# All window groups of a deformable convolution transposed on TensorE, in place of odd row pairs copied by DMA

## The chip, the cores and the metric
The kernel runs on 1 core of one Trainium2 chip. The metric is device time of one execution in microseconds. TensorE does matmuls and transposes into PSUM, VectorE and ScalarE read PSUM and write SBUF, GpSimd does elementwise work, and SP (SyncE) issues most transfers.

## The reference
Two layers over x of shape (8, 64, 16, 16), each behind a group norm and added to its input:
```python
x = x + _L0_conv_ref(_gn(x), W_qkv, b_qkv, W1, b1, W2, b2, Wp, bp)   # local 3x3 attention with 8 heads, with a gate
x = x + _L1_conv_ref(_gn(x), w_om, b_om, w_dcn)
# second layer:
om = conv3x3(x, w_om) + b_om                      # 108 channels: offsets dy, dx and a mask, 4 groups x 9 taps
v = bilinear samples of x at (h + ki - 1 + dy, w + kj - 1 + dx), per group and tap, times sigmoid(mask)
out = relu(einsum('ogck,bgckhw->bohw', w_dcn, v))
```

## The kernel before
The channels of two images lie on the 128 partitions (half 0: images 0 to 3, half 1: images 4 to 7), so there are four image slots j = 0 to 3. The first 59 us are the attention layer, which the change does not touch. Then the second layer starts: a 3x3 convolution in five pieces (`convolve`, L1151) makes offsets and masks, and the main loop (`sampling`, L1335 on TensorE, L945 on VectorE, L622 on ScalarE, L474 on GpSimd) runs over t = 9 i + m, image i = 0 to 7 and step m = 0 to 8, one step per tap. The order of work is written out by hand: tables say at which (i, m) each extra piece is done, each engine's queue is in order, and semaphores tie them.

In a step TensorE spreads the y weights of the next tap (`spread_y`, L1231), every second step the x weights (`select_x`), and VectorE multiplies the two into `smp_prod` (`multiply`, L888). At steps 6, 7, 8 and at 0, 2, 3 of the next image TensorE multiplies these with windows of the input (`block_of_products`, L1286; matmul at L1267). VectorE weighs them with the mask (`values`, L904); at step 5 of the next image TensorE makes the output channels (`final`, L1300), and VectorE reads them at step 6 (`accumulate`, L917).

A window is a pair of image rows, laid out with its pixels on the partitions. It comes about so: `stage` (L842, VectorE) spreads one image slot over the four groups into a buffer, `windows` (L1167, TensorE) transposes four row pairs into one PSUM bank, a "group", and `window_out` copies the bank to `xs` (L586 on ScalarE for even groups, L883 on VectorE for odd ones). `windows_out` (L1181) is TensorE's wait for that copy. A slot has 9 pairs that begin at an even row and 8 that begin at an odd row. Before, only the 36 even pairs are transposed (9 groups). The odd pairs are put together from halves of the even ones by eight SBUF to SBUF transfers on SP's queue (`odd_pairs`, L364, issued at L370 and L371), for slot 0 behind offset piece 1 and for slots 1 to 3 behind piece 2; TensorE waits for them at step 6 of images 0 to 3 (L1355).

`PAIRS_AT` says at which (i, m) a group is transposed and in which bank: groups 0 and 1 ahead of the loop, 2 to 7 at image 0, steps 0 to 5, in bank 4, group 8 at image 1, step 2, in bank 6. Bank 4 is also written by the first and last products, bank 6 by the middle ones and by `final`, so these wait for the copies. VectorE takes its copy one step after the transposes. `STAGE_AT` puts the staging of slots 1, 2 and 3 at steps 0, 1 and 3 of image 0.

Of the kernel before, what the change touches and what calls it, by code (L numbers as in the profile page):

```python
# [5 lines left out]
B, C, H, W = 8, 64, 16, 16  # L6
HW = H * W
HALVES = 2
J = B // HALVES
# [46 lines left out]

EVENS, ODDS = 9, 8  # L60
INNER = [(j, 0, m) for j in range(J) for m in range(1, EVENS + 1)] + [(j, 1, m) for j in range(J) for m in range(1, ODDS + 1)]
EDGE = [(j, odd, m) for j in range(J) for odd, m in ((0, 0), (0, 10), (1, 0), (1, 9))]
PAIRROWS = INNER + EDGE
SLOT = {w: n for n, w in enumerate(PAIRROWS)}
GROUPS = {True: J * EVENS // 4, False: len(PAIRROWS) // 4}
YW, YP = [HW, 2 * HW, 2 * HW], [0, 1, 3]
MSLOT = 3 * BANK + 3 * HW

# [5 lines left out]
PIECES = [(0, 0, HW), (0, HW, BANK), (1, 0, BANK), (2, 0, BANK), (3, 0, BANK)]  # L74
PIECE_OF = {0: 0, 1: 1, 2: 2, 4: 3, 6: 4}
CONV_BANK = [4, 0, 6, 6, 4]
PAIRS_AT = {(0, m): (2 + m, 4) for m in range(6)} | {(1, 2): (8, 6)}
PARTS_AT = {(0, m + 1): (2, m) for m in range(5)} | {(1, m + 2): (3, m) for m in range(5)} | {(4, m): (4, m) for m in range(5)}
STAGE_AT = {(0, 0): 1, (0, 1): 2, (0, 3): 3}
LAST_CONV = 3  # L80
FAR = 5
CHUNK, VALS, SLICES = 3, 3, 6
# [25 lines left out]
def bass_local_attention_then_deformable_conv(nc, x, cf, wom, sel16, rows16, out):  # L108
# [8 lines left out]
    with ExitStack() as ctx:  # L117
# [179 lines left out]
        s_byrows = sem("s_byrows")  # L297
        s_staged, s_ybias, s_shiftbias = sem("s_staged"), sem("s_ybias"), sem("s_shiftbias")
        s_tr, s_xsa, s_xsd = sem("s_tr"), sem("s_xsa"), sem("s_xsd")
        s_odd = [sem(f"s_odd{j}") for j in range(J)]  # L300
        s_mb, s_mask = sem("s_mb"), sem("s_mask")
        s_sely, s_absy, s_hiy, s_uy, s_loy = (sem(n) for n in ("s_sely", "s_absy", "s_hiy", "s_uy", "s_loy"))
        s_uy0 = sem("s_uy0")
# [8 lines left out]
               s_mb: SLICES * len(CONV), s_mask: SLICES * len(CONV), s_tr: groups(None), s_xsa: (groups(None) + 1) // 2,  # L312
               s_xsd: groups(None) // 2}

        FEWER = {s_tr: 12, s_xsa: 6, s_xsd: 6}

        def reach(eng, signal, n, it):

# [22 lines left out]
        @block.sync  # L341
        def _(sp):
            for c in range(2):
                sp.dma_start(xin[:, c * BANK:(c + 1) * BANK], x[:, c * BANK:(c + 1) * BANK]).then_inc(s_x[c], 16)
            sp.dma_start(bcast[:, 2 * DG * P:], sel16["bcast"][:, 3 * DG * P:]).then_inc(s_bcast, 16)
            sp.dma_start(womt[:, :], wom).then_inc(s_wom, 16)
            sp.dma_start(selx[:, :].bitcast(u16), sel16["selx"]).then_inc(s_selxd, 16)
            sp.dma_start(bcast[:, 0:2 * DG * P], sel16["bcast"][:, DG * P:3 * DG * P]).then_inc(s_byd, 16)
            sp.dma_start(sely[:, :].bitcast(u16), sel16["sely"]).then_inc(s_sel, 16)
            for k in range(3):  # L350
                for a in range(2):
                    sp.dma_start(selm[:, k * P + a * C:k * P + (a + 1) * C].bitcast(u16).rearrange("p (d c) -> p d c", d=DG),
                                 mask_columns(sel16["selm"], 3 * a + k)).then_inc(s_sel, 16)
                sp.dma_start(selm[:, 3 * P + k * C:3 * P + (k + 1) * C].bitcast(u16).rearrange("p (d c) -> p d c", d=DG),
                             mask_columns(sel16["selm"], 6 + k)).then_inc(s_sel, 16)
            for k in "xym":
                sp.dma_start(stack[k][STACK:STACK + 2, :].bitcast(u16), rows16["x" if k == "x" else "y"]).then_inc(s_rows, 16)

            sp.wait_ge(s_x2, 2)
            for h in range(HALVES):  # L360
                sp.dma_start(x2seq[:, :].rearrange("c (j h n) -> c j h n", j=J, h=HALVES)[:, :, h, :],
                             images(x2)[h * C:(h + 1) * C]).then_inc(s_x2seq, 16)

            def odd_pairs(j):  # L364

                last = EVENS * (j + 1) - 1
                sp.wait_ge(s_xsa, last // 8 + 1)
                sp.wait_ge(s_xsd, (last // 4 + 1) // 2)
                to = (J * EVENS + j * ODDS) * P
                sp.dma_start(xs[0:C, to:to + ODDS * P], xs[C:P, j * EVENS * P:(j * EVENS + ODDS) * P]).then_inc(s_odd[j], 16)  # L370
                sp.dma_start(xs[C:P, to:to + ODDS * P], xs[0:C, (j * EVENS + 1) * P:EVENS * (j + 1) * P]).then_inc(s_odd[j], 16)  # L371

            for p, piece in enumerate(PIECES):
                for i in range(3):
                    sp.wait_ge(s_parts, 3 * p + i + 1)
                    sp.dma_start(*sent("y", piece, i)).then_inc(s_stack["y"][p], 16)
                for i in range(3):
                    if p:
                        sp.dma_start(*sent("x", piece, i)).then_inc(s_stack["x"][p], 16)
                for i in range(3):  # L380
                    if p:
                        whole = (piece[0], 0, BANK)
                        sp.dma_start(*sent("m", whole, i)).then_inc(s_stack["m"][p], 16)
                if p == 1:
                    odd_pairs(0)
                if p == 2:
                    for j in range(1, J):
                        odd_pairs(j)
            for i in range(B):
                sp.wait_ge(s_y, i + 1)  # L390
                sp.dma_start(in_order(out, i), result[:, i * HW:(i + 1) * HW]).then_inc(s_out, 16)
            sp.wait_ge(s_out, 16 * B)
            sp.wait_ge(s_choice, 1)
            passes = sp.value_load(choice[0:1, 0:1], min_val=1, max_val=SHIFTS)
            with sp.If(passes > 1):
                for i in range(B):
                    sp.wait_ge(s_y, B + i + 1)
                    sp.dma_start(in_order(out, i), result[:, i * HW:(i + 1) * HW]).then_inc(s_out, 16)
                sp.wait_ge(s_out, 2 * 16 * B)
# [94 lines left out]
        def _(act):  # L494
# [150 lines left out]
            window_out(0, 0, 2)  # L645
            distance_y(0, 1, 0)
            hat_x(1, 0)
            distance_y(0, 2, 0)
            offsets(2)
            sampling(0)  # L650
# [15 lines left out]
        def _(dve):  # L666
# [278 lines left out]
            def sampling(it):  # L945
                for t in range(T):
                    i, m = divmod(t, STEPS)
                    multiply(t, it)
                    if m == 8:
                        values(i, 0, it)  # L950
                    if m == 1 and i:
                        values(i - 1, 1, it)
                    if m == 4 and i:
                        values(i - 1, 2, it)
                    if m == FINAL + 1 and i:
                        accumulate(i - 1, it)
                        if isinstance(it, int):
                            finish(i - 1, 1)
                    if isinstance(it, int):
                        if (i, m - 1) in PAIRS_AT:  # L960
                            g, src = PAIRS_AT[i, m - 1]
                            if g % 2:
                                window_out(g, it, src)
                        if (i, m) in PARTS_AT:
                            offset_part(*PARTS_AT[i, m])
                        if (i, m) in STAGE_AT:
                            stage(STAGE_AT[i, m])
                        if (i, m) == (FAR - 1, 8):
                            dve.wait_ge(s_amaxed, len(PIECES))
                            nc.vector.tensor_reduce(amax[:, len(PIECES):], amax[:, 0:len(PIECES)], AX.X,  # L970
                                                    ALU.max).then_inc(s_amax, 1)
                        if (i, m) == (FAR, 4):
                            farthest()
# [37 lines left out]
        def _(pe):  # L1011
# [323 lines left out]
            def sampling(it):  # L1335
                for t in range(T):
# [8 lines left out]
                        nc.tensor.matmul(bank(6)[0:1, 0:OM], amax[:, len(PIECES):], ident[0:OM, 0:OM], start=True,  # L1345
                                         stop=True).then_inc(s_amaxT, 1)
                    if m in BLOCKS:
                        if i == 0 and m == 6 and isinstance(it, int):
                            windows_out(7, it)
                        if i == 0 and m == 8 and isinstance(it, int):  # L1350
                            pe.wait_ge(s_omraw, 4)
                        if (i, m) == (LAST_CONV, 6) and isinstance(it, int):
                            pe.wait_ge(s_omraw, 5)
                        if i < J and m == 6 and isinstance(it, int):
                            pe.wait_ge(s_odd[i], 16 * 2)  # L1355
                        block_of_products(i, *BLOCKS[m], it)
                        if (i, m) == (B - 1, 8):
                            block_of_products(i, *LATE[0], it)
# [16 lines left out]
                        spread_mask(*MASKS[i][m], it)  # L1375
                    if (i, m) in PAIRS_AT and isinstance(it, int):
                        g, dst = PAIRS_AT[i, m]
                        if i == 0:
                            windows_out(g - 1, it)
                        else:  # L1380
                            pe.wait_ge(s_vals, VALS * (i - 1) + 2)
                        if g in (2, 4, 6):
                            pe.wait_ge(s_staged, g // 2 + 1)
                        windows(g, it, dst)
                    if m == FINAL and i:
                        if i == 1 and isinstance(it, int):
                            windows_out(8, it)
                        if i == FAR and isinstance(it, int):
                            pe.wait_ge(s_choice, 1)
                        final(i - 1, it)  # L1390
# [22 lines left out]
            select_x(1, 0)  # L1413
            pe.wait_ge(s_omraw, 2)
            spread_y(0, 0)
            pe.wait_ge(s_absy, 2)
            select_y(0, 2, 0)
            convolve(2, 4)
# [128 lines left out]
```

## Time and profile before
| what | value |
|---|---|
| median of 3 runs (lowest, highest) | 198.66 us (198.6, 199.01) |
| the profiled execution's own time, its span | 199.01 us, 196.9 us |
| mean granted TensorE clock | 0.997 of 2.4 GHz |
| busy: TensorE matmul, VectorE, ScalarE, GpSimd | 175.6, 158.0, 103.9, 86.3 us |
| transposes of windows (L1178) | 36 |
| window copies: ScalarE (L589), VectorE (L886) | 5, 4 |

The span runs from the first to the last instruction. A group of rows names an engine, a line, an operation with out<-in, and in brackets how long the engine stood idle just before and what it waited for. TensorE has two rows, PE for matmuls and PEld for its weight loads, which overlap. SPq is SP's queue of transfers.

### The profile page before, as it was taken

Reading aid. Unit: us, or ns where it says so; the run is one execution under the profiler, and the core shown is the slowest. Engines: PE = TensorE matmul, PEld = TensorE weight load, DVE = VectorE, ACT = ScalarE, POOL = GpSimd, SP = SyncE. Lnnn points to the kernel's source line nnn. Section 1 sums busy time; section 2 is a strip of 40 time slices with the busy share of each in tenths; the row PEclk is TensorE's granted clock in tenths of the full one; section 3 lists DMA queues with packets and bytes.
Section 4 is the critical chain, followed back from the end, with each engine's and each line's share of the span. In section 5 each row is a group of like instructions: output and inputs, shape, how many; then the busy total and the mean of one; then the engine's idle time right before and its main releaser. Section 6 shows DMA issues by size and latency. Waiting matters only on the chain.

```text
span 196.9 us, 4523 instructions
## 1 busy us (share of the span) xinstructions
PE 175.6 (89%) x1774; PEld 123.8 (63%) x1774; DVE 158.0 (80%) x264; ACT 103.9 (53%) x195; POOL 86.3 (44%) x103
## 2 busy tenths in 40 slices
PE   0299996997979998999997999999889999999990
PEld 0224963653337545457686999648667788998880
DVE  0899958996559799984989998618999898999932
ACT  1136228610003795559856878537837868777000
POOL 8334983568020349504614527402733626636000
PEclk9999999999999999999999999999999999999998
DMA  6940000000040012216351000000012100000000
GB/s 187 346 39 3 3 0 0 3 0 0 0 107 3 26 35 49 82 33 153 86 123 52 4 3 0 3 0 0 12 30 59 28 3 17 3 17 2 20 0 22
DMA packets 9140, 7.65 MB, mean 39 GB/s; under 512 B 5015, under 2 KB 7589, under 8 KB 9113
## 3 DMA queue, kind: packets, MB, share of 16 engines
q1 hardware_dynamic: 8729, 6.35, 12.8%
q10 hardware_dynamic: 288, 0.89, 1.4%
q8 instruction: 16, 0.26, 0.6%
q14 instruction: 11, 0.09, 0.1%
q0 software_dynamic: 96, 0.06, 0.1%
HBM read 2.82 MB, written 0.52 MB: 17 GB/s over the span
## 4 chain that ended last, share of the span: by engine, by line
PE 69%; DVE 13%; ACT 7%; issue 4%; DMA 3%; POOL 1%; SPq 0%; DVEq 0%
PE ps L1267 19%; PE ps L1241 11%; PE ps L1161 10%; PE ps L1057 4%; DVE smp_prod L790 3%; DMA x_parts<-in_x 3%; PE ps L1226 3%; PE ps L1094 3%; PE ps L1309 3%; PE ps L1315 3%; PE ps L1040 3%; PE ps L1025 2%; DVE smp_prod L901 2%; PE ps L1212 2%; PE ps L1178 2%
## 5 line engine op out<-in xcount | busy, mean ns | idle before, releaser
L901 DVE TENSOR_TENSOR smp_prod<-ps,hx_selx 128x768 f32<-128x768 f32 x72 | 67.0, 952 | 7.3 <-PE ps L1241 6.3
L1267 PE MATMUL ps<-smp_prod,windows_attention 128*64 128x192 f32 (+2 forms) x512 | 54.5, 336 | 0.1
L1267 PEld LDWEIGHTS ps<-smp_prod,windows_attention 128*64 128x64 f32 x512 | 38.9, 136 | 5.1 <-DVE windows_attention L886 0.4
L1241 PE MATMUL ps<-haty,by_rows 128*64 128x256 f16 x432 | 38.8, 274 | 2.4 <-DVE smp_prod L901 2.2
L465 POOL TENSOR_SCALAR disty<-disty 64x512 f32<-64x512 f32 (+1 forms) x23 | 12.8, 557 | 58.8 <-ACT haty L610 58.7
L1241 PEld LDWEIGHTS ps<-haty,by_rows 128*64 128x64 f16 x432 | 26.5, 109 | 7.5 <-DVE smp_prod L901 3.9
L618 ACT ACTIVATE hx_selx<-ps 128x512 f32<-128x512 f32 x36 | 21.3, 592 | 16.5 <-PE ps L1226 16.5
L472 POOL TENSOR_TENSOR haty<-disty,haty 64x512 f16<-64x512 f32 (+1 forms) x23 | 24.0, 1046 | 1.9
L1161 PE MATMUL ps<-conv_staged 128*108 128x512 f32 (+1 forms) x60 | 23.3, 521 | 0.7 <-ACT x_parts L582 0.6
L620 ACT ACTIVATE hx_selx<-hx_selx 128x512 f32<-128x512 f32 x36 | 22.7, 631 | 1.1
L915 DVE TENSOR_TENSOR vals_attw<-ps,windows_attention 128x384 f32<-128x384 f32 x24 | 13.3, 553 | 5.8 <-PE ps L1267 3.2
L605 ACT ACTIVATE disty<-ps 128x512 f32<-128x512 f32 (+1 forms) x24 | 12.5, 520 | 8.8 <-PE ps L1212 8.1
L468 POOL TENSOR_SCALAR disty<-disty 64x512 f32<-64x512 f32 (+1 forms) x23 | 15.7, 684 | 1.9
L1226 PE MATMUL ps<-stack_x,selx 110*64 110x256 bf16 x144 | 15.9, 272 | 0.0
L1161 PEld LDWEIGHTS ps<-conv_staged 128*108 128x108 f32 x60 | 9.5, 172 | 8.1 <-issue 5.8
L610 ACT ACTIVATE haty<-disty 128x512 f16<-128x512 f32 (+1 forms) x24 | 13.4, 559 | 0.8
L596 ACT COPY windows_attention<-ps 128x512 f32<-128x512 f32 (+1 forms) x24 | 11.2, 468 | 4.7 <-PE ps L1195 2.7
L582 ACT ACTIVATE x_parts<-ps,kept 108x256 f32<-108x256 f32 (+1 forms) x3 | 1.6, 540 | 22.1 <-PE ps L1161 22.1
L436 POOL TENSOR_TENSOR smp_prod<-smp_prod 128x1024 f32<-128x1024 f32 x4 | 9.4, 2361 | 6.0 <-DVE smp_prod L790 6.0
L1094 PE MATMUL ps<-smp_prod,kept 128*128 128x512 f32 x20 | 9.6, 611 | 1.6 <-POOL smp_prod L436 1.6
L790 DVE TENSOR_TENSOR smp_prod<-ps,windows_attention 128x1024 f32<-128x1024 f32 x9 | 10.5, 1212 | 0.1
L1226 PEld LDWEIGHTS ps<-stack_x,selx 110*64 110x64 bf16 x144 | 9.9, 110 | 0.0
(140 smaller groups left out, 262.5 us busy)
## 6 DMA issues: line engine op xcount, KB each, us to landing
windows_attention<-windows_attention SPq DMA_DIRECT2D x8, 256.0 KB, 3.8
x_parts<-in_x SPq DMA_DIRECT2D x2, 256.0 KB, 5.3
bcast<-in_bcast SPq DMA_DIRECT2D x2, 256.0 KB, 6.6
x2seq<-x_parts SPq DMA_DIRECT2D x2, 256.0 KB, 3.8
out<-x_parts SPq DMA_DIRECT2D x8, 64.0 KB, 2.3
vals_attw<-in_cf ACTq DMA_DIRECT2D x1, 480.0 KB, 5.9
stack_m<-x_parts SPq DMA_DIRECT2D x12, 36.0 KB
kept<-in_cf ACTq DMA_DIRECT2D x1, 390.5 KB, 4.4
```

Source lines behind the costliest of these rows:

```text
L468: nc.gpsimd.tensor_scalar(d, d, -1.0, 1.0, ALU.add, ALU.mult).then_inc(s_uy, 1)
L472: nc.gpsimd.tensor_tensor(hi, d, hi, ALU.add).then_inc(s_loy, 1)
L610: nc.scalar.activation(haty[i % 2][:, YP[e] * HW:YP[e] * HW + w], d, ACT.Relu, bias=1.0, scale=-1.0).then_inc(s_hiy, 1)
L618: nc.scalar.activation(h, bank(5), ACT.Abs).then_inc(s_absx, 1)
L620: nc.scalar.activation(h, h, ACT.Relu, bias=1.0, scale=-1.0).then_inc(s_hatx, 1)
L790: nc.vector.tensor_tensor(grid(prod[:, t * N:(t + 1) * N]), grid(bank(PB[pos % 3], 2)), shifted(vpad, t), ALU.mult).then_inc(s_pv, 1)
L901: nc.vector.tensor_tensor(pairs, rows, cols.unsqueeze(1).to_broadcast([P, QUARTERS, HW]), ALU.mult).then_inc(s_mult, 1)
L1094: ins = nc.tensor.matmul(bank(2 + c), ident, prod[:, t * N + c * BANK:][:, 0:BANK], start=(t == 0), stop=(t == 6))
L1161: ins = nc.tensor.matmul(bank(CONV_BANK[p])[0:OM, lo:hi], womt[:, k * OM:(k + 1) * OM], shifted(dup[h], 3 * ky + 2 * single)[:, j:j + (hi ...
L1226: ins = nc.tensor.matmul(bank(5)[h * C:(h + 1) * C, k * HW:(k + 1) * HW], selx[:, tap * P + h * C:tap * P + (h + 1) * C], stack["x"][:, i ...
L1241: ins = nc.tensor.matmul(ps[h * C:(h + 1) * C, at:at + HW], by_matrix(a, QUARTERS - 1 - k)[:, h * C:(h + 1) * C], haty[i % 2][:, p * HW:(p ...
L1267: return nc.tensor.matmul(dst[:, at:at + strips * 3 * SP].rearrange("p (s k n) -> p s k n", k=3, n=SP), rows, sampled(i, ki, m, first, str ...
```

## The change
All 68 row pairs are transposed on TensorE. They are ordered by slot, so slot j has its 17 pairs in a row; there are 17 groups, copied to SBUF by ScalarE (9) and VectorE (8). The transfers of the odd pairs, their semaphores and TensorE's wait for them go. Groups 0 to 2 are transposed ahead of the loop (2 in bank 4, behind the first y spreading; its copy on ScalarE stands behind that engine's second x weights), groups 3 to 8 at image 0 steps 0 to 5, groups 9, 10 and 11 at image 1 steps 2, 3 and 5, groups 12, 13 and 14 at image 2 steps 2, 3 and 5, groups 15 and 16 at image 3 steps 2 and 3. Those at steps 2 and 3 use bank 6, those at step 5 bank 4. The staging of slots 2 and 3 moves to steps 2 and 7 of image 0. VectorE copies an odd group of bank 4 in images 1 to 3 in the same step, the others one step later.

```diff
-EVENS, ODDS = 9, 8
-INNER = [(j, 0, m) for j in range(J) for m in range(1, EVENS + 1)] + [(j, 1, m) for j in range(J) for m in range(1, ODDS + 1)]
+INNER = [(j, odd, m) for j in range(J) for odd in range(2) for m in range(1, 10 - odd)]
-GROUPS = {True: J * EVENS // 4, False: len(PAIRROWS) // 4}
+GROUPS = {True: len(INNER) // 4, False: len(PAIRROWS) // 4}
-PAIRS_AT = {(0, m): (2 + m, 4) for m in range(6)} | {(1, 2): (8, 6)}
+EARLY = 3
+PAIRS_AT = {(0, m): (EARLY + m, 4) for m in range(6)} | {
+    (1, 2): (9, 6), (1, 3): (10, 6), (1, 5): (11, 4), (2, 2): (12, 6), (2, 3): (13, 6), (2, 5): (14, 4),
+    (3, 2): (15, 6), (3, 3): (16, 6)}
-STAGE_AT = {(0, 0): 1, (0, 1): 2, (0, 3): 3}
+STAGE_AT = {(0, 0): 1, (0, 2): 2, (0, 7): 3}
...
-            def odd_pairs(j):
-
-                last = EVENS * (j + 1) - 1
-                sp.wait_ge(s_xsa, last // 8 + 1)
-                sp.wait_ge(s_xsd, (last // 4 + 1) // 2)
-                to = (J * EVENS + j * ODDS) * P
-                sp.dma_start(xs[0:C, to:to + ODDS * P], xs[C:P, j * EVENS * P:(j * EVENS + ODDS) * P]).then_inc(s_odd[j], 16)
-                sp.dma_start(xs[C:P, to:to + ODDS * P], xs[0:C, (j * EVENS + 1) * P:EVENS * (j + 1) * P]).then_inc(s_odd[j], 16)
...
             hat_x(1, 0)
+            window_out(2, 0, 4)
             distance_y(0, 2, 0)
...
-                        if (i, m - 1) in PAIRS_AT:
-                            g, src = PAIRS_AT[i, m - 1]
-                            if g % 2:
+                        for at in (m - 1, m):
+                            g, src = PAIRS_AT.get((i, at), (0, 0))
+                            if g % 2 and (at == m) == (i > 0 and src == 4):
                                 window_out(g, it, src)
...
-                        if i == 0 and m == 6 and isinstance(it, int):
-                            windows_out(7, it)
+                        if i < 3 and m == 6 and isinstance(it, int):
+                            windows_out(8 + 3 * i, it)
...
-                        if i < J and m == 6 and isinstance(it, int):
-                            pe.wait_ge(s_odd[i], 16 * 2)
...
-                        if i == 0:
+                        if i == 0 or m == 3:
                             windows_out(g - 1, it)
                         else:
-                            pe.wait_ge(s_vals, VALS * (i - 1) + 2)
-                        if g in (2, 4, 6):
-                            pe.wait_ge(s_staged, g // 2 + 1)
+                            pe.wait_ge(s_vals, VALS * (i - 1) + (2 if m == 2 else 3))
+                        if g in (4, 8, 12):
+                            pe.wait_ge(s_staged, {4: 2, 8: 3, 12: 4}[g])
                         windows(g, it, dst)
                     if m == FINAL and i:
-                        if i == 1 and isinstance(it, int):
-                            windows_out(8, it)
+                        if i in (1, 2, 3) and isinstance(it, int):
+                            windows_out(7 + 3 * i, it)
...
             spread_y(0, 0)
+            windows(2, 0, 4)
             pe.wait_ge(s_absy, 2)
```

## Rows read from the trace of the kernel before

**Rows 1.** The page's first part: busy us, share of the span, instructions.
```profile
PE 175.6 (89%) x1774; PEld 123.8 (63%) x1774; DVE 158.0 (80%) x264; ACT 103.9 (53%) x195; POOL 86.3 (44%) x103
```

**Rows 2.** Images 0, 1, 2, 3: length, busy PE, PEld, DVE, ACT, POOL; clock, DMA share.
```profile
73.00:92.90 19.90, 19.23 (x165) 10.91 (x166) 15.88 (x20) 13.61 (x26) 9.95 (x11) 1.00 0.28 71
92.90:106.00 13.10, 11.92 (x154) 9.01 (x148) 12.12 (x20) 10.45 (x21) 5.67 (x9) 1.00 0.41 103
106.00:118.80 12.80, 12.72 (x185) 11.72 (x187) 12.14 (x18) 9.47 (x19) 5.53 (x9) 1.00 0.05 12
118.80:137.00 18.20, 18.10 (x190) 13.13 (x187) 11.04 (x16) 11.58 (x21) 6.43 (x10) 1.00 0.00 1
```

**Rows 3.** Whom TensorE waited for, 73 to 137 us: total, times, longest.
```profile
PE ps L1241 <- DVE smp_prod L901: 1.0, 1, 1.0
...
PEld ps L1178 <- ACT windows_attention L589: 0.5, 2, 0.3
PEld ps L1267 <- DVE windows_attention L886: 0.4, 1, 0.4
```

**Rows 4.** Timeline (start, us, engine): odd-pair transfers, image 1's first products; time to landing.
```profile
90.35 0.59 SPq L371 DMA_DIRECT2D windows_attention<-windows_attention  x1
...
98.70 0.60 SPq L371 DMA_DIRECT2D windows_attention<-windows_attention  x1
...
102.09 1.03 PE L1267 MATMUL ps<-smp_prod,windows_attention 128*64 128x192 f32 x8
...
DMA to landing us min/median/max: 3.7/3.8/4.7
```

**Rows 5.** Timeline: one group of transposes in image 1 and what follows.
```profile
96.75 0.66 PE L1178 MATMUL ps<-kept,x_parts 128*128 128x128 f32 x4
...
97.33 0.25 PEld L1241 LDWEIGHTS ps<-haty,by_rows 128*64 128x64 f16 x6 [0.17 <-issue]
```

**Rows 6.** The two lines of window copies: duration ns min/median/max.
```profile
L589 ACT COPY windows_attention<-ps x5: 567/568/586, 69.6 to 97.6; 128x512 f32<-128x512 f32 x5
...
L886 DVE COPY windows_attention<-ps x4: 675/678/692, 70.1 to 87.4; 128x512 f32<-128x512 f32 x4
```

**Rows 7.** Timeline: ScalarE ahead of the first convolution step of the loop.
```profile
71.34 0.58 ACT L618 ACTIVATE hx_selx<-ps 128x512 f32<-128x512 f32 x1
...
73.64 0.67 ACT L582 ACTIVATE x_parts<-ps,kept 108x512 f32<-108x512 f32 x1
...
74.36 1.11 PE L1161 MATMUL ps<-conv_staged 128*108 128x512 f32 x2 [0.56 <-ACT x_parts L582]
```

**Rows 8.** Timeline of image 0: VectorE at steps 2 and 3, TensorE's group.
```profile
78.50 0.88 DVE L865 TENSOR_TENSOR x_parts<-x_parts 108x512 f32<-108x512 f32 x1
...
79.41 0.96 DVE L901 TENSOR_TENSOR smp_prod<-ps,hx_selx 128x768 f32<-128x768 f32 x1
80.29 0.42 DVE L867 CAST x_parts<-x_parts 108x512 bf16<-108x512 f32 x1
80.74 1.60 DVE L847 TENSOR_TENSOR x_parts<-tall,own_group 128x1152 f32<-128x1152 f32 x1
...
81.67 0.60 PE L1178 MATMUL ps<-kept,windows_attention 128*128 128x128 f32 x4
```

**Rows 9.** Timeline of image 1: VectorE, and TensorE's wait behind it.
```profile
99.73 0.56 DVE L915 TENSOR_TENSOR vals_attw<-ps,windows_attention 128x384 f32<-128x384 f32 x1 [0.74 <-ACT windows_attention L596]
...
103.00 0.41 DVE L923 COPY x_parts<-ps 64x256 f32<-64x256 f32 x1
...
106.08 0.52 PE L1241 MATMUL ps<-haty,by_rows 128*64 128x256 f16 x6 [1.00 <-DVE smp_prod L901]
```

**Rows 10.** Timeline of image 3: the values, the last convolution, VectorE behind it.
```profile
125.01 0.56 DVE L915 TENSOR_TENSOR vals_attw<-ps,windows_attention 128x384 f32<-128x384 f32 x1 [0.23 <-PE ps L1267]
...
125.62 0.26 PEld L1161 LDWEIGHTS ps<-conv_staged 128*108 128x108 f32 x2 [0.37 <-DVE vals_attw L915]
...
129.80 0.96 DVE L901 TENSOR_TENSOR smp_prod<-ps,hx_selx 128x768 f32<-128x768 f32 x1 [3.27 <-PE ps L1241]
```

More of the change, by code:

```diff
@@ L299, in bass_local_attention_then_deformable_conv @@
         s_tr, s_xsa, s_xsd = sem("s_tr"), sem("s_xsa"), sem("s_xsd")
-        s_odd = [sem(f"s_odd{j}") for j in range(J)]
         s_mb, s_mask = sem("s_mb"), sem("s_mask")
@@ L313, in bass_local_attention_then_deformable_conv @@
                s_xsd: groups(None) // 2}
-        FEWER = {s_tr: 12, s_xsa: 6, s_xsd: 6}
+        FEWER = {s_tr: 4, s_xsa: 2, s_xsd: 2}
         def reach(eng, signal, n, it):
@@ L383, in _ @@
                         sp.dma_start(*sent("m", whole, i)).then_inc(s_stack["m"][p], 16)
[L384 to L388, printed above, removed]
             for i in range(B):
```

## The prediction
> **What bounds the kernel now.** I first read the engine totals of the page: TensorE is busy 89% of the span, VectorE 80% [rows 1]. Totals don't say which of the two sets the pace where the change acts, so I next cut the span into the stretches of the loop: the stretch ahead of it, image 0, image 1, image 2, image 3 [rows 2]. The reader is to see that TensorE leaves 0.67 us of 19.90 in image 0, 1.18 of 13.10 in image 1, 0.08 of 12.80 in image 2 and 0.10 of 18.20 in image 3, while VectorE leaves 4.02, 0.98, 0.66 and 7.16. TensorE is therefore the bound in images 0, 2 and 3; in image 1 the two engines take turns. The list of who TensorE waited for between 73 and 137 us says whom it meets: a wait of 1.0 us for VectorE's multiply (its weight load beside it is the same stop), two waits for a window copy of ScalarE, 0.5 us together [rows 3]. None of its waits in that list is for a transfer.
>
> **What goes away.** Eight transfers of 256 KB on SP's queue, two for each of four image slots, and TensorE's wait for them ahead of the first products of images 0 to 3. The pair that image 1 needs is issued at 90.35 and the last pair at 98.70; a transfer of that line lands after 3.7 to 4.7 us, so by 95.1 and 103.4 [rows 4]. Image 1's first products start at 102.09, image 3 begins at 118.80 [rows 2]. Both waits are met about 7 us or more before they are asked, and their removal is worth 0. The transfers lie on SP, which no engine is queued behind except for the pieces of offsets: those of the fourth piece start earlier without the odd pairs, but they serve image 4, whose first y distances are asked for inside image 3. Worth 0 as well.
>
> **What comes.** The groups of four transposes rise from 9 to 17, so 8 groups with 32 transposes on TensorE, 4 copies on ScalarE and 4 on VectorE. One group inside the loop today (image 1) starts at 96.75 and TensorE's next instruction, the weight load for the y spreading, starts at 97.33 [rows 5]: 0.58 us, call it 0.59 with the matmul behind it. The copies take 0.57 us on ScalarE and 0.68 us on VectorE [rows 6]. The Trainium skill, "TensorE: Matmul & The Clock Gate", Part 4: PE-mode transpose, gives about 275 ns for a transpose in a kernel's context; charged one after the other the 32 would be 8.8 us by that page (an estimate), where the group in the row needs 0.58 us for four, so 4.7 us for 32, and the row decides.
>
> By place, each against the profiled time of 199.01 us (span 196.9, and 2.1 around it):
>
> Ahead of the loop: one group more (group 2). TensorE has to fit 0.59 us in where it waits for ScalarE anyway. ScalarE does not: its records from 71.34 to 74.3 stand back to back (x distance and hat, y distance and hat, offsets), and TensorE's first convolution step of the loop waits for the end of that row, at 74.36 [rows 7]. Group 2's copy stands in the middle of it, so +0.57. Bounds: 0 (if another row of ScalarE moves) and 0.95 (the transposes with their 0.26 us of issue gap, and 0.1).
>
> Image 0 has six groups before and after, but their copies swap engines: ahead group 2 at step 0 was ScalarE's, now group 3 at step 0 is VectorE's. VectorE has to wait for it before it can do the offset pieces and its second multiply, since its queue is in order. Then comes staging, moved from steps 1 and 3 to steps 2 and 7: it now stands between the second half of a piece and the fourth multiply, the one at 79.41 [rows 8]. I add VectorE up: the convolution step at 74.36 shifts to 74.93 and takes 1.11 [rows 7], group 3's transposes 0.6, so its copy ends at 76.65 + 0.68 = 77.3; piece cast 0.42, third multiply 0.96, piece 0.88, staging 1.60, fourth multiply 0.96, copy of group 5 0.68 [rows 8] end at 82.8, 0.04 us of gap between each 83.0. TensorE wants that bank for the next group at 81.67 before [rows 8], 82.25 after the first +0.57. So it waits some 0.7 us, my value for image 0. Bounds: -0.9 (all window waits of rows 3 and 0.4 ahead of the first products gone, because 1.60 us of staging now follows those products) and +1.3.
>
> Image 1 has three groups in place of one, and TensorE has room for 1.18 of the two extra groups' 1.17. VectorE gets two copies. Group 9's falls in front of an idle of 0.74 us, where it waits for a mask; group 11's falls in front of a chain that has no idle until TensorE stands waiting at 106.08 for its multiply [rows 9]. So 0.68 us from VectorE. TensorE's two groups also push the final products, which end near 102.0 and whose reader on VectorE starts at 103.00; 1.2 later they are slightly past VectorE's own delay of 0.7. I take +0.9. Bounds: 0 and 2 x 0.59 + 2 x 0.68 = 2.5.
>
> Image 2 has three new groups and TensorE 0.08 us of room: 3 x 0.59 - 0.08 = +1.7. Bounds: 0.7 (one copy on VectorE alone, the transposes between other work) and 2.3 (0.17 us of issue gap at each, as in rows 5).
>
> Image 3 has two new groups, 1.18 us. TensorE stands 0.37 us before the last convolution, for the values of VectorE, which gets one copy of 0.68 in front of them; the convolution that follows is on TensorE alone, VectorE idles 3.27 us for it [rows 10]. TensorE's own delay less the 0.37 is 0.81, VectorE's delay is 0.68; the later of the two counts, and 0.1 for their being out of step: +0.9. Bounds: 0.6 and 1.9.
>
> From image 4 on the instructions are the same, and I see nothing there that would make up for a late start. Sum: 0.57 + 0.7 + 0.9 + 1.7 + 0.9 = +4.8 us, 203.8 us beside the profiled 199.01. The median of the runs (198.66) is 0.35 lower, so 203.5 is my number. The bounds add up to 0.4 and 9.0; all at one end at once is unlikely.
>
> **Rivals.**
> *VectorE alone pays.* The transposes fit into gaps that the modelled matmul ends hide, and only four copies of 0.68 us count: +2.7, 201.4. For it: VectorE is at 12.12 of 13.10 and 12.14 of 12.80 us in images 1 and 2. Against it: the chain of the end runs through TensorE all through image 2, and rows 5 show a group moving the next instruction by its full length.
>
> *Transposes and copies in series.* Groups 9/10, 12/13 and 15/16 share one bank, one step apart, and the final products wait for the second of each. If each of these six waits cost the whole copy, 3 x 0.57 + 3 x 0.68 = 3.75 us come on top: 207.3. Against it: in image 0, where all groups share a bank too, TensorE's waits for such copies were 0.5 and 0.4 us over seven groups, because a step of other work lies between. The Trainium skill, "Perfetto Trace Analysis", Optimizing Tensor Performance, asks for independent groups of matmuls to rotate through different PSUM banks so that a copy overlaps the next group; by that rule this change, which sets the pairs in one bank, would end here. Half of it, 205.4, is the price if only the later ones of a pair wait.
>
> *Faster, by staging that leaves image 0's front.* If VectorE rather than TensorE held image 0, moving 1.60 us of staging behind the first products would give back the 0.9 us of waits, and this is the gain only if each transposed group hides under TensorE's issue gaps: 199.01 - 0.9, that is 197.8 in the median. The point from which it decides is the price of a group: below 0.11 us (0.9 over 8). Rows 5 show 0.58.
>
> *The change does nothing to the time.* The same cover with no relief, 198.7: it needs the 8 groups and 4 copies all under waits, and image 2 has 0.08 us of them.
>
> **Chances.** Forecast 0.66; VectorE alone 0.15; series 0.13; faster 0.03; nothing 0.03. The predicted time is the forecast's, 203.5. The range takes in most of the two neighbours: from 200.9, below VectorE alone, to 206.2, past half of the series. A measurement of this kernel tells a difference of about 0.2% from none: faster by more 0.03, within 0.03, slower 0.94.
>
> **What would show it.** In the changed profile the transposes' line has 68 matmuls, the SP rows for the odd pairs are gone, the copies number 9 and 8. Image 2's stretch is longer by 1.7 us with TensorE still full; image 3's by 0.9; TensorE waits for the copy of group 5 in image 0; VectorE's row from the values of image 0 to 106 is 0.7 to 1.2 us longer; from image 4 on the stretches are equal. I am wrong in the main step if image 2 grows by under 1 us, or if waits for window copies sum to over 2 us; wrong on the transfers if some stretch gets shorter.

## The result: 203.86 us, 2.5% slower

The changed kernel takes 203.86 us (median of 4 runs, 203.82 to 203.88) against 198.77 us for the kernel before (4 runs, 198.60 to 199.01): a ratio of 1.0252, 95% interval 1.0235 to 1.0269. The forecast was 203.5, with a range of 200.9 to 206.2.

The first part of the page of the changed kernel, to be held against [rows 1], and the first of its transfer queues (packets, MB, share of 16 engines):

```profile
PE 180.4 (89%) x1806; PEld 125.7 (62%) x1806; DVE 160.8 (80%) x268; ACT 106.5 (53%) x199; POOL 84.6 (42%) x103
...
q1 hardware_dynamic: 8089, 4.25, 8.1%
```

32 matmuls more on TensorE, 4 operations more on VectorE and on ScalarE, and 2.1 MB less on the queue, as the change says. The shares of TensorE and VectorE are what they were: the added work made the span longer and left them as full.

The same four stretches as in [rows 2], each ended within 0.2 us of the start of the same multiply (length, busy PE, PEld, DVE, ACT, POOL, then clock, DMA share, GB/s), of the changed kernel:

```profile
73.00:93.70 20.70, 19.85 (x166) 10.83 (x166) 16.08 (x20) 14.36 (x27) 7.88 (x11) 1.00 0.08 21
93.70:107.40 13.70, 13.16 (x162) 9.88 (x156) 13.41 (x22) 10.16 (x20) 5.45 (x9) 1.00 0.06 16
107.40:122.40 15.00, 14.88 (x198) 12.44 (x199) 12.90 (x19) 10.89 (x22) 5.99 (x9) 1.00 0.04 11
122.40:141.80 19.40, 19.40 (x196) 13.45 (x193) 11.61 (x17) 12.30 (x22) 6.40 (x10) 1.00 0.00 1
```

The stretches grew by 0.8, 0.6, 2.2 and 1.2 us, in sum 4.8 us of the 5.1 between the medians. The rest lies behind image 3: from the start of VectorE's last multiply to the end of the span the profiled execution of the kernel before takes 10.8 us, that of the changed kernel 11.1. The first experiment below runs the same instructions there as the kernel before and takes 11.0, so a difference of this size is scatter. In images 2 and 3 TensorE leaves 0.12 and 0.00 us; in image 1 it leaves 0.54 and VectorE 0.29. The share of the transfers in images 0 and 1 falls from 0.28 and 0.41 to 0.08 and 0.06, and nothing gets shorter for it. TensorE's granted clock is 1.00, its upper level of 2.4 GHz, in all four, as before.

For the experiments the stretches are cut more finely, at the starts of VectorE's first multiply of images 0, 1, 2, 3 and 4 and of its last. The starts are those of the timelines; a column is how much longer that stretch is than in the kernel before ("late" means groups 9 to 16; what each kernel does is told under Experiments):

| kernel | to image 1 | image 1 | image 2 | image 3 | images 4 to 7 | sum |
|---|---|---|---|---|---|---|
| changed | +0.77 | +0.65 | +2.14 | +1.24 | +0.01 | +4.80 |
| before, no odd transfers | 0.00 | 0.00 | 0.00 | 0.00 | 0.00 | +0.01 |
| changed, quarter of the late transposes | +0.76 | +0.48 | +1.15 | +0.58 | -0.02 | +2.95 |
| changed, late transposes twice | +0.76 | +1.96 | +3.44 | +2.10 | 0.00 | +8.28 |
| changed, short late copies | +0.77 | +0.19 | +2.13 | +1.24 | +0.02 | +4.35 |
| changed, late copies on ScalarE | +0.75 | +0.09 | +2.14 | +1.23 | 0.00 | +4.22 |
| changed, staging back | +0.75 | +0.65 | +2.13 | +1.23 | -0.02 | +4.75 |
| changed, group 2's copy later | +0.76 | +0.65 | +2.14 | +1.24 | 0.00 | +4.79 |
| changed, group 5's copy on ScalarE | +0.39 | +0.65 | +2.14 | +1.24 | 0.00 | +4.41 |
| changed, both of these | +0.13 | +0.65 | +2.13 | +1.24 | -0.02 | +4.13 |
| before, groups in the wait | -0.92 | 0.00 | +0.52 | +0.01 | 0.00 | -0.39 |
| before, groups in the wait, copy first | -0.92 | 0.00 | +0.03 | 0.00 | 0.00 | -0.89 |

Where the instructions are the same, a stretch repeats to 0.02 us from trace to trace; whole times scatter by some 0.3 us around the sums.

### The profile page after: what moved, and what is told of

The parts are those of the page before. It is cut to its first block, busy times and chain, and to the rows that moved or that the text cites. A ratio compares the mean times of both kernels' runs of the same rounds, so it can differ in the third digit from the quotient of the medians.

```text
span 202.1 us, 4583 instructions
## 1 busy us (share of the span) xinstructions
PE 180.4 (89%) x1806; PEld 125.7 (62%) x1806; DVE 160.8 (80%) x268; ACT 106.5 (53%) x199; POOL 84.6 (42%) x103
## 4 chain that ended last, share of the span: by engine, by line
PE 65%; DVE 17%; ACT 7%; issue 4%; DMA 3%; POOL 2%; SPq 0%; DVEq 0%; POOLq 0%
PE ps L1255 19%; PE ps L1229 11%; PE ps L1149 9%; PE ps L1045 4%; PE ps L1166 4%; DVE smp_prod L777 3%; PE ps L1214 3%; DMA x_parts<-in_x 3%; PE ps L1297 3%; PE ps L1082 3%; DVE smp_prod L888 3%; PE ps L1303 3%; PE ps L1200 2%; PE ps L1183 1%; ACT haty L596 1%
## 5 line engine op out<-in xcount | busy, mean ns | idle before, releaser
L1255 PE MATMUL ps<-smp_prod,windows_attention 128*64 128x192 f32 (+2 forms) x512 | 54.3, 336 | 0.0
L1255 PEld LDWEIGHTS ps<-smp_prod,windows_attention 128*64 128x64 f32 x512 | 38.5, 136 | 5.3 <-ACT windows_attention L575 0.3
L451 POOL TENSOR_SCALAR disty<-disty 64x512 f32<-64x512 f32 (+1 forms) x23 | 12.6, 547 | 65.5 <-ACT haty L596 65.4
L1229 PE MATMUL ps<-haty,by_rows 128*64 128x256 f16 x432 | 38.0, 274 | 2.0 <-DVE smp_prod L888 1.8
L1229 PEld LDWEIGHTS ps<-haty,by_rows 128*64 128x64 f16 x432 | 25.2, 109 | 7.8 <-DVE smp_prod L888 3.8
L1214 PE MATMUL ps<-stack_x,selx 110*64 110x256 bf16 x144 | 15.4, 272 | 0.0
L454 POOL TENSOR_SCALAR disty<-disty 64x512 f32<-64x512 f32 (+1 forms) x23 | 14.1, 612 | 1.9
```

The costliest lines, as they stand in the source:

```text
L454: nc.gpsimd.tensor_scalar(d, d, -1.0, 1.0, ALU.add, ALU.mult).then_inc(s_uy, 1)
L1214: ins = nc.tensor.matmul(bank(5)[h * C:(h + 1) * C, k * HW:(k + 1) * HW], selx[:, tap * P + h * C:tap * P + (h + 1) * C], stack["x"][:, i ...
L1229: ins = nc.tensor.matmul(ps[h * C:(h + 1) * C, at:at + HW], by_matrix(a, QUARTERS - 1 - k)[:, h * C:(h + 1) * C], haty[i % 2][:, p * HW:(p ...
L1255: return nc.tensor.matmul(dst[:, at:at + strips * 3 * SP].rearrange("p (s k n) -> p s k n", k=3, n=SP), rows, sampled(i, ki, m, first, str ...
```

## What image 2 looks like

Timeline of the changed kernel (start, length, engine and line, with the idle time ahead in brackets), TensorE in image 2 around groups 12, 13 and 14 (L1200 selects y weights, L1229 spreads them, L1255 are products, L1297 is `final`):

```profile
112.56 0.38 PE L1200 MATMUL ps<-stack_y,s_sely 110*64 110x256 bf16 x2
...
112.87 0.32 PEld L1166 LDWEIGHTS ps<-kept,windows_attention 128*128 128x128 f32 x3 [0.33 <-issue]
...
113.46 0.25 PEld L1229 LDWEIGHTS ps<-haty,by_rows 128*64 128x64 f16 x6 [0.17 <-issue]
...
113.81 1.06 PE L1255 MATMUL ps<-smp_prod,windows_attention 128*64 128x288 f32 x9
...
114.99 0.42 PEld L1166 LDWEIGHTS ps<-kept,x_parts 128*128 128x128 f32 x4 [0.17 <-issue]
...
115.58 0.25 PEld L1229 LDWEIGHTS ps<-haty,by_rows 128*64 128x64 f16 x6 [0.17 <-issue]
...
116.69 0.42 PEld L1166 LDWEIGHTS ps<-kept,x_parts 128*128 128x128 f32 x4 [0.20 <-issue]
...
117.27 0.41 PEld L1297 LDWEIGHTS ps<-vals_attw,wa 128*64 128x64 f32 x5 [0.17 <-issue]
```

The same place in the kernel before, without a group:

```profile
111.12 0.38 PE L1212 MATMUL ps<-stack_y,s_sely 110*64 110x256 bf16 x2
111.23 0.60 PE L1241 MATMUL ps<-haty,by_rows 128*64 128x256 f16 x6
111.56 1.08 PE L1267 MATMUL ps<-smp_prod,windows_attention 128*64 128x288 f32 x8
```

A group takes 0.58 or 0.59 us from its first weight load to that of its successor, which is the value of [rows 5]. But each group also has an issue gap ahead of it, 0.33, 0.17 and 0.20 us, where TensorE's stream turns from one kind of matmul to another. [rows 5] began at the group's first load and left the gap ahead of it outside. In image 2 of the kernel before TensorE's weight loads have no gap of more than 0.13 us, so these gaps, and the 0.17 behind each group, come with the groups. From the y selection to the products it takes 0.44 us before and 1.25 with group 12 between, so 0.81 for this group; over the image it is 2.14 for three, 0.71 each. None of the three stops is a wait for a copy.

## Experiments

The diffs are cut to the lines that matter; where copies or transposes move, the semaphore waits and counts that belong to them move too.

**The transfers.** In the kernel before, the transfers and TensorE's wait for them go, and the products of odd pairs read another window:

```diff
-                n = SLOT[j, ki % 2, m + ki // 2]
+                n = SLOT[j, 0, m + ki // 2] if (j, ki % 2, m + ki // 2) in INNER else SLOT[j, ki % 2, m + ki // 2]
...
-                if p == 1:
-                    odd_pairs(0)
-                if p == 2:
-                    for j in range(1, J):
-                        odd_pairs(j)
...
-                        if i < J and m == 6 and isinstance(it, int):
-                            pe.wait_ge(s_odd[i], 16 * 2)
```

> The kernel before without the eight transfers of the odd pairs and without TensorE's wait for them; the products of the odd pairs read the even window of the same number in their place, so the same matmuls run on other data. Theory (the transfers were wholly hidden, as TensorE never waited for one): 198.8 us, within 0.2% of the kernel before. Rival (the transfers cost something: contention on the way into SBUF, or their place in SP's queue in front of the offset pieces): 0.5 us or more faster, and VectorE's operations of image 0 shorter.

Measured: 199.20 us (10 runs) beside 198.76 for the kernel before, ratio 1.002 (1.0004 to 1.0036), so no gain; from the first multiply to the last the trace is that of the kernel before to 0.01 us. The odd pairs are not made in this kernel; everything that the engines do is the same. VectorE's operations are as long without the transfers as in [rows 8]:

```profile
78.55 0.89 DVE L860 TENSOR_TENSOR x_parts<-x_parts 108x512 f32<-108x512 f32 x1
...
80.80 1.59 DVE L842 TENSOR_TENSOR x_parts<-tall,own_group 128x1152 f32<-128x1152 f32 x1
```

The transfers cost nothing, neither as a wait nor as traffic.

**Fewer transposes.** One transpose in place of four in groups 9 to 16, which leaves three quarters of these windows stale:

```diff
-                for k in range(4):
+                for k in range(1 if g >= 9 and isinstance(it, int) else 4):
```

> The changed kernel with one transpose in place of four in each of groups 9 to 16 (24 transposes left out, three quarters of those windows are stale); waits and copies stay. Theory (TensorE pays for each transpose, 0.14 us): 24 x 0.14 = 3.4 us faster than the changed kernel, 200.5 us. If a good part of a group's 0.6 to 0.8 us is a fixed turn between the matmuls and not the transposes, the sum of what is left is still 8 x some 0.3. Rival (VectorE and the copies pay): 203.9 us, no change.

Measured: 202.00 us, 1.9 below the changed kernel where 3.4 were expected. The direction is the theory's, the size is not. The table says why: image 2 loses 0.99 us for 9 transposes and image 3 0.65 for 6, which is 0.11 us each and not 0.14; image 1 loses 0.17 for 9, so there TensorE was not what the time hung on.

**More transposes.** Each transpose of groups 9 to 16 twice:

```diff
-                for k in range(4):
+                for k in [0, 1, 2, 3] * (2 if g >= 9 and isinstance(it, int) else 1):
```

> The changed kernel with each transpose of groups 9 to 16 done twice into the same columns (32 transposes more, no copy more). Theory (TensorE pays 0.14 us for each): 32 x 0.14 = 4.5 us slower than the changed kernel, 208.4 us. Rival (VectorE and the copies pay, TensorE has room): 203.9 to 205 us.

Measured: 207.69 us, +3.8 where 4.5 were expected. Image 2 grows by 1.30 us for 12 transposes, image 3 by 0.86 for 8, image 1 by 1.31 for 12: 0.11 us each in all three, once TensorE is the bound. With 3, 12 and 24 transposes image 2 is longer by 1.15, 2.14 and 3.44 us, a straight line that meets zero transposes at 0.82. So a group of image 2 costs 4 x 0.109 = 0.44 us for its transposes and 0.27 us for being there at all, 0.71 together. In image 3 the line meets zero at 0.36 for two groups; with TensorE's wait of 0.37 before the last convolution [rows 10], which is gone in the changed kernel and so covered a part, that is 0.37 each, and 0.80 for a group.

**Short copies.** The copies of groups 9 to 16 cut to 64 of 512 columns, on both engines (the diff shows VectorE's; the rest of these windows is stale):

```diff
+                w = C if g >= 9 and isinstance(it, int) else BANK
-                nc.vector.tensor_copy(xs[:, g * BANK:(g + 1) * BANK], bank(src)).then_inc(s_xsd, 1)
+                nc.vector.tensor_copy(xs[:, g * BANK:g * BANK + w], bank(src)[:, 0:w]).then_inc(s_xsd, 1)
```

> The changed kernel with the copies of groups 9 to 16 cut from 512 to 64 columns (the rest of those windows is stale), on both engines; all transposes stay. Theory (TensorE pays, copies lie beside it): at most 0.5 us faster, 203.4 to 203.9 us. Rival (VectorE pays 0.68 us for each of its copies, or TensorE waits for copies in series): 4 x 0.5 = 2 us or more faster, 201.9 us or less.

Measured: 203.62 us. Images 2 and 3 don't move by 0.01 us: five groups' copies, three of them followed by a step that needs their bank, lie wholly beside other work. Image 1 falls from +0.65 to +0.19. So the rival in which TensorE waits for the copies of the paired groups in series is out, and of images 1 to 3 the copies cost something in image 1 alone.

**Late copies on ScalarE.** The copies of groups 9, 11, 13, 15:

```diff
-                        if g % 2 == 0:
+                        if g % 2 == 0 or g >= 9:
                             window_out(g, it, src)
```

> The changed kernel with the copies of groups 9, 11, 13 and 15 on ScalarE in place of VectorE. Theory (TensorE pays in images 2 and 3, where short copies changed nothing; in image 1 VectorE pays, where they took 0.46 us off): 0.4 us faster than the changed kernel, 203.4 us, all of it in image 1. Rival (the copies cost the same wherever they are, as TensorE waits for them): no change, 203.9; or slower if ScalarE's own row becomes late.

Measured: 203.30 us. Image 1 falls to +0.09, the others stay to 0.02. Image 1's cost is VectorE's copies: with them on ScalarE the two extra groups cost 0.09 us, so they fit almost wholly into the 1.18 us that TensorE left there [rows 2].

**Staging back.** `STAGE_AT = {(0, 0): 1, (0, 1): 2, (0, 3): 3}` in the changed kernel:

> The changed kernel with the staging of slots 2 and 3 at steps 1 and 3 of image 0, as in the kernel before, instead of 2 and 7. Theory (the staging stands in VectorE's queue in front of the copy of group 5, for which TensorE waits, wherever it is put in steps 1 or 2; the second one at step 3 comes in front of the copy of group 7): between 0 and +0.8 us against the changed kernel. Rival (moving the staging back out of image 0's front was what kept image 0 cheap): 1.0 us or more slower, 204.9 us or more.

Measured: 204.01 us, and in the trace the same +0.75 up to image 1. Inside image 0 VectorE's multiplies of steps 2 to 6 are 1.5 to 2.3 us later than in the kernel before, counted from the first multiply; by the first multiply of image 1 it is 0.75, as much as without the move. The place of the staging decides nothing for the time of the changed kernel.

**The front.** In the changed kernel's trace the first convolution step of the loop starts 0.50 us later than in [rows 7], held by ScalarE's row as forecast, and TensorE waits for the copy of group 5 (82.51; the load at 83.10 is the next one behind the group):

```profile
74.86 0.26 PEld L1149 LDWEIGHTS ps<-conv_staged 128*108 128x108 f32 x2 [0.94 <-ACT x_parts L568]
...
76.45 0.69 DVE L873 COPY windows_attention<-ps 128x512 f32<-128x512 f32 x1 [1.48 <-PE ps L1166]
...
76.56 1.16 POOL L458 TENSOR_TENSOR haty<-disty,haty 64x512 f16<-64x512 f32 x1
...
77.06 0.95 DVE L849 CAST x_parts<-x_parts 108x512 bf16<-108x512 f32 x1
...
82.51 0.42 PEld L1166 LDWEIGHTS ps<-kept,smp_prod 128*128 128x128 f32 x4 [1.01 <-DVE windows_attention L873]
83.10 0.25 PEld L1229 LDWEIGHTS ps<-haty,by_rows 128*64 128x64 f16 x6 [0.17 <-issue]
...
88.89 0.52 PEld L1255 LDWEIGHTS ps<-smp_prod,windows_attention 128*64 128x64 f32 x8 [0.28 <-ACT windows_attention L575]
```

The last two in the kernel before:

```profile
82.20 0.25 PEld L1241 LDWEIGHTS ps<-haty,by_rows 128*64 128x64 f16 x6 [0.17 <-issue]
...
88.10 0.52 PEld L1267 LDWEIGHTS ps<-smp_prod,windows_attention 128*64 128x64 f32 x8 [0.38 <-DVE windows_attention L886]
```

So TensorE is 0.50 us late behind the first stop, 0.90 behind the second and 0.79 at the first products: the second stop adds 0.40 and not its whole 1.01, since TensorE stands for 0.26 and 0.29 us at the same group in the kernel before too. The prediction had added both stops. The copy of group 2 was therefore put behind the offsets:

```diff
-            window_out(2, 0, 4)
             distance_y(0, 2, 0)
             offsets(2)
+            window_out(2, 0, 4)
```

> The changed kernel with ScalarE's copy of group 2 behind the y distance and the offsets instead of in front of them. Theory (the group ahead of the loop costs what its copy adds to ScalarE's full row before the first convolution step of the loop, 0.50 us in the traces, and its transposes cost nothing): the convolution step comes 0.5 us earlier, and 0.3 to 0.5 us of it last, 203.4 to 203.6 us. Rival (TensorE's transposes ahead of the loop are the cost): no change, 203.9 us.

Measured: 204.05 us, no change, +0.76 in the trace. The theory failed, and the time is the rival's. The same rows of this kernel, which as a whole lies 0.19 us later:

```profile
74.57 0.26 PEld L1149 LDWEIGHTS ps<-conv_staged 128*108 128x108 f32 x2 [0.46 <-ACT x_parts L568]
...
76.76 1.16 POOL L458 TENSOR_TENSOR haty<-disty,haty 64x512 f16<-64x512 f32 x1
...
77.00 1.19 DVE L849 CAST x_parts<-x_parts 108x512 bf16<-108x512 f32 x1
...
82.69 0.42 PEld L1166 LDWEIGHTS ps<-kept,smp_prod 128*128 128x128 f32 x4 [1.25 <-DVE windows_attention L873]
```

The convolution step does come 0.5 us earlier (74.57 less 0.19, against 74.86), with group 2's transposes still ahead of it; they did not hold it, so the rival's cause, the transposes, is not the one either. 8 us on TensorE stands at the same place, its wait for group 5's copy 0.24 longer (and one for group 2's copy in between). VectorE's row came no earlier: its cast starts 0.25 us sooner and takes 0.24 us longer, since it ends about 0.27 us after GpSimd's operation beside it, in both kernels. The new theory, that VectorE's row sets the time of the second stop whether or not the first is there, was put to two more kernels. The first moves only the copy of group 5 to ScalarE:

```diff
-                        if g % 2 == 0:
+                        if g in [0, 2, 4, 5, 6, 8, 10, 12, 14, 16]:
                             window_out(g, it, src)
```

> The changed kernel with the copy of group 5 on ScalarE in place of VectorE. Theory (what image 0 pays is set by VectorE's row: cast, multiply, piece, staging, multiply, copy of group 5, for which TensorE waits 1.0 us): TensorE's later convolution steps of image 0 come 0.4 us earlier, down to the 0.5 us that ScalarE's copy of group 2 sets at the first one, so 0.3 to 0.4 us faster than the changed kernel, 203.5 us. Rival (VectorE's row is late for its multiplies too, and those hold TensorE in place of the copy): no change, 203.9 us.

> The changed kernel with both edits: the copy of group 2 behind the y distance and the offsets (alone it gave nothing), and the copy of group 5 on ScalarE. Theory (the two stops lie behind one another and each hides the other): together 0.6 to 0.8 us faster than the changed kernel, 203.1 to 203.3 us, more than the sum of the two alone. Rival: as with group 5's copy alone, 203.5 us, or no change.

Measured: 203.81 and 203.47 us; in the traces +0.39 and +0.13 for the way to image 1, against +0.77. Alone the two edits gave 0.01 and 0.38 us, together 0.64, which is more than their sum: the first stop shows only once the second is gone. The whole times are weaker evidence. With both edits the median is 0.39 us below the changed kernel, above the 203.1 to 203.3 expected; for the one edit it moved by 0.05 only, the time that its rival gives. Both differ from the traces by no more than the scatter of whole times, so the sizes rest on the traces.

**A version of the kernel before that is faster.** If a group costs 0.7 us where TensorE is full and nothing where it waits, the kernel before has one group too many in image 0. Group 7 goes to image 1, step 2, where group 8 was, and group 8 to step 7, where TensorE waits for VectorE. `PAIRS_AT` of the kernel before, with the last slot's transfers behind offset piece 3:

```diff
-PAIRS_AT = {(0, m): (2 + m, 4) for m in range(6)} | {(1, 2): (8, 6)}
+PAIRS_AT = {(0, m): (2 + m, 4) for m in range(5)} | {(1, 2): (7, 6), (1, 7): (8, 6)}
...
-                    for j in range(1, J):
+                    for j in range(1, J - 1):
                         odd_pairs(j)
+                if p == 3:
+                    odd_pairs(J - 1)
```

> The kernel before, with the transfers kept, and its last two groups moved: group 7 from image 0 step 5 to image 1 step 2 (where group 8 was), group 8 to image 1 step 7, where TensorE stands about 1 us waiting for VectorE; the transfers of the last slot are issued after the fourth offset piece. Theory (TensorE pays about 0.6 us for a group where it is full and nothing where it waits, and image 0 loses its wait of 0.4 us for group 7's copy): 0.6 to 1.0 us faster than the kernel before, 197.8 to 198.2 us. Rival (the place before the products of step 8 has ScalarE's copy in its way, and what image 0 gains is lost there): 198.8 us, no change, or slower.

Measured: 198.72 us (12 runs) beside 199.13, ratio 0.9978 (0.9967 to 0.9990). The way to image 1 is 0.92 us shorter, as reckoned; 0.52 is lost again in image 2's column, at the products of step 8:

```profile
105.42 0.59 ACT L591 COPY windows_attention<-ps 128x512 f32<-128x512 f32 x1
...
106.06 0.69 PEld L1269 LDWEIGHTS ps<-smp_prod,windows_attention 128*64 128x64 f32 x12 [0.57 <-ACT windows_attention L591]
```

Here both the theory and its rival are seen, each in its place; the whole time is the rival's 198.8 rather than the 197.8 to 198.2 of the theory. The second version puts group 8 and its copy in front of that step's mask on both engines:

```diff
+                    if (i, m) == (1, 7) and isinstance(it, int):
+                        window_out(8, it, 6)
                     if m in MASKS[i]:
                         mask_out(*MASKS[i][m], it)
```

> The version before (transfers kept, group 7 at image 1 step 2, group 8 at image 1 step 7), with group 8's transposes in front of that step's mask on TensorE and its copy in front of the mask's on ScalarE. Theory (in the version before TensorE waited 0.57 us for this copy, behind the mask's copy of 0.57): 0.3 to 0.5 us faster than it, 198.1 to 198.5 us, and 0.7 us faster than the kernel before. Rival (the mask's copy, now second, is waited for in its place): no change against the version before, 198.7 us.

Measured: 198.26 us beside 199.01, ratio 0.9963 (0.9951 to 0.9976). The wait is gone:

```profile
104.85 0.57 ACT L591 COPY windows_attention<-ps 128x512 f32<-128x512 f32 x1
...
105.46 0.69 PEld L1271 LDWEIGHTS ps<-smp_prod,windows_attention 128*64 128x64 f32 x12
```

It gains 0.89 us in the trace and 0.75 by the medians: a small gain, but the interval leaves out 1, and it keeps the transfers.

## Why the prediction came out, step by step

- *The bound.* TensorE in images 2 and 3: as said. In image 1 VectorE's copies were the cost and TensorE's groups were not. In image 0 VectorE's row holds TensorE too, below.
- *The transfers, worth 0.* Confirmed by leaving them out [rows 4].
- *Ahead of the loop +0.57 and image 0 +0.7.* This step missed: 0.77 was paid and not 1.27. The two stops are there. The first cost 0.50. The second added 0.40 and not 0.7, and at the first products 0.11 came back. The sum for VectorE put the end of group 5's copy at 83.0; it ended at 82.46, because the piece took 0.68 and the staging 1.36 us where [rows 8] had 0.88 and 1.60, though the cast took 0.95 in place of 0.42. The sum also let VectorE's row start from the late convolution step, so that without the first stop the second would come 0.57 earlier; it did not, and taking the first away gave 0.01.
- *Image 1, +0.9.* Measured +0.65. The mechanism was right: VectorE's copies count (0.56 us of it goes when they are on ScalarE), TensorE's groups fit. The extra 0.2 for the final products was not paid.
- *Image 2, +1.7.* Measured +2.14. The term that was too small is the price of a group: 0.59 us by [rows 5], 0.71 in fact. The gap ahead of a group stood outside the row that it was measured by. The upper bound (2.3) did allow for a gap, but took the 0.17 of [rows 5], which is the gap behind the group and already in the 0.58.
- *Image 3, +0.9.* Measured +1.24, the same term: 2 groups of 0.80 less the 0.37 that TensorE used to wait.
- *From image 4 on, nothing.* Measured +0.01.

The errors are -0.50, -0.25, +0.44 and +0.34 us. They cancel to 0.03, which is luck: the sum of the stretches is right, its terms are not. The 0.36 us between 203.5 and the median of 203.86 lies outside the stretches: 0.29 is what the medians differ by beyond 4.80, and the kernel before came out at 198.77 and not at the 198.66 that the forecast started from.

One sign of being wrong was met by its letter: waits for window copies of over 2 us in all. The profile gives TensorE 2.3 us of them in the changed kernel. But 0.78 and 0.26 us of these are gaps that the kernel before has at the same places and of the same length, put down there to the issue or to another copy. The longer one, first of the changed kernel, then of the one before:

```profile
73.45 0.25 PEld L1229 LDWEIGHTS ps<-haty,by_rows 128*64 128x64 f16 x6 [0.78 <-ACT windows_attention L575]
```

```profile
73.06 0.25 PEld L1241 LDWEIGHTS ps<-haty,by_rows 128*64 128x64 f16 x6 [0.78 <-issue]
```

What is left, 1.01 and 0.28 us, lies in image 0; there is none in images 1 to 3.

Of the rivals, *VectorE alone pays* holds for image 1, and not for images 2 and 3. *Copies in series* is refuted by the short copies. The Trainium skill, "Perfetto Trace Analysis", Optimizing Tensor Performance, asks for groups of matmuls to rotate through PSUM banks; here groups 12/13 and 15/16 shared a bank one step apart and paid nothing for it. Between groups 12 and 13 TensorE has 1.5 us of other work (113.46 to 114.99), and a copy takes 0.59 or 0.69. *Faster by moving the staging* has nothing for it: moving it back left image 0 as it was. The 275 ns that the Trainium skill, "TensorE: Matmul & The Clock Gate", Part 4: PE-mode transpose, gives for a bf16 transpose in a kernel is near the length of one f32 record here (272 to 331 ns); what another transpose in a row costs here is 0.109 us.

## What to carry to other kernels

The transfers for which no engine waited cost nothing here, and the work that replaced them on a full engine cost its whole price: 2.1 MB of hidden transfers were traded for 32 transposes and 8 copies, and 4.8 us lost. Price a small group of instructions by the distance between its neighbours with and without it, not by its own rows, since the gap ahead of it belongs to it. Of two stops on the same stretch, ask what sets the time of the second when the first is gone, before both are added. Where small groups must go on a full engine, look for the step in which it waits: moving one more group there, without any saving of work, gave 0.4%.

## What the runs showed that was not expected

VectorE and GpSimd hold each other up when both work from SBUF to SBUF. VectorE's cast takes 0.42 us alone [rows 8], 0.95 and 1.19 beside GpSimd's operation of 1.16 us, and ends 0.27 to 0.29 us after that ends, as in the rows above. It goes the other way too: GpSimd's operation at 75.86 of the changed kernel takes 0.62 us, the same one in the kernel before 1.61, when it runs beside VectorE's staging (start, length, first the changed kernel):

```profile
75.86 0.62 POOL L454 TENSOR_SCALAR disty<-disty 64x512 f32<-64x512 f32 x1
```

and the kernel before:

```profile
75.46 1.65 DVE L847 TENSOR_TENSOR windows_attention<-tall,own_group 128x1152 f32<-128x1152 f32 x1
...
75.98 1.61 POOL L468 TENSOR_SCALAR disty<-disty 64x512 f32<-64x512 f32 x1
```

The staging itself takes 1.65 us there and 1.36 in the changed kernel, where no GpSimd operation runs beside it. By these rows the cast is why VectorE's row of image 0 did not move when its input came earlier; no run changed GpSimd's operations to test it. The Trainium skill, "SBUF — State Buffer", SBUF: two separate sides, states an exclusive lock on a port pair that the two engines share, held for a whole instruction. It limits this on VectorE's side to operations in a two-port mode or with two SBUF inputs, and says that transfers don't take part. The durations here fit a lock, though no trace shows the mode of the cast, and in the run without transfers VectorE's durations are unchanged.

What stays open: what the 0.13 us are that are left on the way to image 1 with both edits, why the gap ahead of a group of transposes is 0.17 us in one place and 0.33 in another, and why the three gaps of image 2 are 0.70 us together while the three groups cost only 0.37 more than 3 x 0.59. The line through three counts of transposes gives the mean of what a group costs beside its transposes, and no run varied what stands in front of it.
